# Strassen's seven products for three pairs of token tiles in an attention and mixture-of-experts kernel

## The diff under test

Tiles 0 to 9 keep their products. Tiles 10 to 15 are taken in three pairs. For pairs -1 to 2 of such a pair, the two tiles (rows) and gate and up (columns), each cut in two along the 512 features, make one product of 2x2 blocks, done with seven block products of six matmuls each; pair 3 keeps 12 matmuls for each of its four products. The products are accumulated in PSUM where possible, with copies by ScalarE (seed, keep_s5, keep_sw) and additions by VectorE (add_up_a, add_up_b) between them. Of the weights four block sums for each of the four pairs are needed ("units"): GpSimd makes them from reloaded float32 weights during tiles 3 to 8, ScalarE and VectorE split them, and they are stored in DRAM; the reloads and stores are issued on ScalarE's queue. For each pair of tiles the 16 units are loaded again, 512 KB each, through a ring of six buffers, on SyncE's queue. The sums of activations (sums) are made and turned once for each pair of tiles. To make room, the context of batches 2 and 3 is prepared earlier (tiles 3 to 8), its scaling is moved from GpSimd to ScalarE, x_qT is doubled, and the weight scales of one gate and up pair are made equal (one more reduction in each group). The down product of tile 14 moves to the end, behind the last half pair. A pair of tiles runs its attention products one after the other.

```diff
--- before.py
+++ after.py
...
+    T0 = 10
+    LEAD = T0 - 1
+    SUPERS = (TILES - T0) // 2
+    QUADS = PAIRS
+    HK = KC // 2
+    UNIT = HK * CW
...
+        def units():
+            out = []
+            for s in range(SUPERS):
+                last = s == SUPERS - 1
+                for g in range(QUADS):
+                    q = QUADS * s + g
+                    before = [(4, q - 1)] if g else []
+                    out += before + [(5, q)] if last and g == QUADS - 1 else [(5, q)] + before
+                    out += [(6, q), (7, q)]
+                out += [(4, QUADS * s + QUADS - 1)]
+            return out
+        UNITS = units()
+        T_OF = {5: 0, 6: 1, 7: 2, 4: 3}
+        KINDS = (0, 2, 1, 3)
+        P_FULL = {4: p4_full, 5: p5_full, 6: p6_full, 7: p7_full}
...
+            def load_unit(u):
+                kind, q = UNITS[u]
+                if u < RING:
+                    sp.wait_ge(t_lo_done, T_ALL)
+                    for i in range(3):
+                        sp.wait_ge(t_stored[i], 16 * out_uses(i, T_ALL))
+                else:
+                    was, at = UNITS[u - RING]
+                    sp.wait_ge(P_FULL[was], at + 1)
+                sp.dma_start(pieces[u % RING], t_units[4 * (q % QUADS) + T_OF[kind]]).then_inc(ring_in[u % RING], 16)
...
+            def turn_sums(s):
+                if s == 0:
+                    sp.wait_ge(att_full, KC * T0)
+                else:
+                    sp.wait_ge(p1_full, QUADS * (s - 1) + 1)
+                sp.wait_ge(sums_hi_done, s + 1)
+                sp.dma_start_transpose(sumsT[s % 2][HI], sums16[HI]).then_inc(sumsT_in[HI], 16)
+                sp.wait_ge(sums_lo_done, s + 1)
+                sp.dma_start_transpose(sumsT[s % 2][LO], sums16[LO]).then_inc(sumsT_in[LO], 16)
...
+            def make_unit(n):
+                if n is None:
+                    return
+                q, j = n // 4, n % 4
+                gate, up = stage[0], stage[1]
+                b11, b21, b12, b22 = gate[:, 0:UNIT], gate[:, UNIT:], up[:, 0:UNIT], up[:, UNIT:]
+                if j != 2:
+                    pool.wait_ge(t_in[j], (32 if j == 0 else 16) * (q + 1))
+                wait_at(pool, t_made, n)
+                if j == 0:
+                    nc.gpsimd.tensor_tensor(b11, b12, b11, ALU.subtract).then_inc(t_made, 1)
+                elif j == 1:
+                    nc.gpsimd.tensor_tensor(b12, b22, b12, ALU.subtract).then_inc(t_made, 1)
+                elif j == 2:
+                    nc.gpsimd.tensor_tensor(b22, b22, b11, ALU.subtract).then_inc(t_made, 1)
+                else:
+                    nc.gpsimd.tensor_tensor(b21, b21, b22, ALU.subtract).then_inc(t_made, 1)
...
+            def store_unit(n):
+                act.wait_ge(t_lo_done, n + 1)
+                nc.scalar.dma_start(t_units[4 * (n // 4) + KINDS[n % 4]], t_out[n % 3]).then_inc(t_stored[n % 3], 16)
...
+            def hi_unit(n):
+                if n is None:
+                    return
+                q, j = n // 4, n % 4
+                src = stage[(0, 1, 1, 0)[j]][:, (0, 0, UNIT, UNIT)[j]:][:, 0:UNIT]
+                m = chunk(q - 1)
+                act.wait_ge(t_made, n + 1)
+                wait_scale(act, m)
+                if n % 3 == 2:
+                    act.wait_ge(att_full, KC * NB)
+                elif n < 2:
+                    wait_ready(act, 10)
+                wait_at(act, t_stored[n % 3], 16 * out_uses(n % 3, n))
+                nc.scalar.activation(t_out[n % 3][:, 0:UNIT], src, ACT.Copy, scale=w_scale[:, m:m + 1]
+                                     ).then_inc(t_hi_done, 1)
...
+            def seed(G):
+                g, s = G % QUADS, G // QUADS
+                act.wait_ge(p1_full, G + 1)
+                if g == 0:
+                    act.wait_ge(silu_done, (PAIRS + 1) * T0 + 2 * s)
+                elif g == 1:
+                    act.wait_ge(up_read, (PAIRS + 1) * T0 + 2 * s)
+                else:
+                    act.wait_ge(silu_b, G - 1)
+                nc.scalar.copy((gate_ps, up_ps)[G % 2][1][:], gate_ps[0][:]).then_inc(seeded, 1)
...
+            def keep_s5(G):
+                act.wait_ge(p5_full, G + 1)
+                wait_at(act, part_two[1], G - 1)
+                nc.scalar.copy(s5[G % 2], up_ps[0][:]).then_inc(s5_kept, 1)
...
+            def keep_sw(G):
+                act.wait_ge(p6_full, G + 1)
+                wait_at(act, part_two[0], G)
+                nc.scalar.copy(s_w, (gate_ps, up_ps)[G % 2][1][:]).then_inc(sw_kept, 1)
...
+            def silus_a(G):
+                g, s = G % QUADS, G // QUADS
+                act.wait_ge(p2_full, G + 1)
+                wait_at(act, part_two[0], G)
+                if g == 0:
+                    act.wait_ge(up_read, (PAIRS + 1) * T0 + 2 * s - 1)
+                elif s == SUPERS - 1 and g == QUADS - 1:
+                    act.wait_ge(up_read, use(LAST - 1, PAIRS - 1) + 1)
+                n = chunk(g - 1)
+                nc.scalar.activation(silu[:, 0, :], gate_ps[0][:], ACT.Silu, scale=w_back[:, n:n + 1]
+                                     ).then_inc(silu_a, 1)
...
+            def silus_b(G):
+                g, s = G % QUADS, G // QUADS
+                act.wait_ge(p4_full, G + 1)
+                wait_at(act, part_two[1], G)
+                if g == 0:
+                    act.wait_ge(up_read, (PAIRS + 1) * T0 + 2 * s)
+                n = chunk(g - 1)
+                nc.scalar.activation(silu[:, 1, :], (gate_ps, up_ps)[G % 2][1][:], ACT.Silu, scale=w_back[:, n:n + 1]
+                                     ).then_inc(silu_b, 1)
...
+            def product(ps, s, left, right, start, done):
+                m = 0
+                for k in range(HK):
+                    for a, w in HI_LO:
+                        mm = nc.tensor.matmul(ps[:], left(s, a, k), right(w, k), start=start and m == 0, stop=m == 3 * HK - 1,
+                                              skip_group_check=not start)
+                        m += 1
+                mm.then_inc(done, 1)
...
+            def left_sum(i):
+                return lambda s, h, k: sumsT[s % 2][h][:, HK * i + k, :]
...
+            def weight_block(n, row):
+                return lambda h, k: wgu[:, n - 1, h, HK * row + k, :]
...
+            def p1(G):
+                g, s = G % QUADS, G // QUADS
+                if g == 0:
+                    for h in (HI, LO):
+                        pe.wait_ge(zT_in[h], 16 * (T0 + 2 * s - 1))
+                    pe.wait_ge(silu_done, (PAIRS + 1) * T0 + 2 * s - 1)
+                else:
+                    pe.wait_ge(silu_a, G)
+                if s == SUPERS - 1 and g == QUADS - 1:
+                    pe.wait_ge(silu_done, use(LAST - 1, PAIRS - 1) + 1)
+                product(gate_ps[0], s, a11, weight_block(chunk(g - 1), 0), True, p1_full)
...
+            def p5(G):
+                g, s = G % QUADS, G // QUADS
+                if g == 0:
+                    for h in (HI, LO):
+                        pe.wait_ge(sumsT_in[h], 16 * (s + 1))
+                    pe.wait_ge(up_read, (PAIRS + 1) * T0 + 2 * s - 1)
+                else:
+                    pe.wait_ge(up_a_sum, G)
+                if s == SUPERS - 1 and g == QUADS - 1:
+                    pe.wait_ge(up_read, use(LAST - 1, PAIRS - 1) + 1)
+                product(up_ps[0], s, left_sum(0), unit(5, G), True, p5_full)
...
+            def p6(G):
+                pe.wait_ge(seeded, G + 1)
+                product((gate_ps, up_ps)[G % 2][1], G // QUADS, left_sum(2), unit(6, G), False, p6_full)
...
+            def p2(G):
+                pe.wait_ge(seeded, G + 1)
+                product(gate_ps[0], G // QUADS, a12, weight_block(chunk(G % QUADS - 1), 1), False, p2_full)
...
+            def p3(G):
+                pe.wait_ge(s5_kept, G + 1)
+                product(up_ps[0], G // QUADS, left_sum(3), weight_block(chunk(G % QUADS - 1) + 1, 1), False, p3_full)
...
+            def p7(G):
+                pe.wait_ge(sw_kept, G + 1)
+                product((gate_ps, up_ps)[G % 2][1], G // QUADS, left_sum(1), unit(7, G), False, p7_full)
...
+            def p4(G):
+                g, s = G % QUADS, G // QUADS
+                if g == 0:
+                    for h in (HI, LO):
+                        pe.wait_ge(zT_in[h], 16 * (T0 + 2 * s))
+                pe.wait_ge(up_b_sum, G + 1)
+                product((gate_ps, up_ps)[G % 2][1], s, a22, unit(4, G), False, p4_full)
...
+            def plain(t, j):
+                s, i = (t - T0) // 2, t % 2
+                n, k = chunk(PAIRS - 1) + j, use(t, PAIRS - 1)
+                ready = QUADS * (s + 1) - (1 if t == LAST - 1 else 0)
+                if i == 0:
+                    pe.wait_ge((silu_a, up_a_sum)[j], ready)
+                else:
+                    pe.wait_ge(silu_b, ready - 1 + j)
+                m = 0
+                for kc in range(KC):
+                    for a, w in HI_LO:
```

(241 more changed lines are left out.)

699 lines of the change are left out of this document (518 added, 181 removed).

## The program it belongs to

```python
x = x + xattn(layernorm(x), ctx)          # FP8-rounded x and ctx, one 512x512 product per batch
x = x + ffn(layernorm(x), ...)
# ffn, for 2048 tokens of 512 features, H = 512, I = 256, K = 8, E = 128, TOPK = 4
probs = softmax(xt @ w_router); topk_p, topk_idx = top_k(probs, 4)
topk_w = topk_p / (sum(topk_p) + EPS)
gate = (xt @ w_gate).reshape(T, K, I); up = (xt @ w_up).reshape(T, K, I)
basis = silu(gate) * up
p = amplitudes[..., 0]**2 + amplitudes[..., 1]**2
mix = p / (sum(p, -1) + EPS)
mixed = einsum('tek,tki->tei', mix[topk_idx], basis)
down = einsum('tei,ih->teh', mixed, w_down)
out = einsum('teh,te->th', down, topk_w * expert_scale[topk_idx])
out += silu(xt @ shared_w_gate) * (xt @ shared_w_up) @ shared_w_down
```

## Where the time went without the edit

| | us | share of the span |
|---|---|---|
| profiled execution | 575.0 | |
| its span | 573.2 | |
| TensorE matmul busy | 533.3 | 93% |
| VectorE busy | 397.1 | 69% |
| ScalarE busy | 235.5 | 41% |
| GpSimd busy | 202.3 | 35% |
| DMA queue q1 (38.56 MB) | | 25.8% of 16 engines |

### One profiled run, no edit

How to read it: one execution, slowest core, us unless ns; L and a number is a source line. 1 busy time by engine, 2 the same in 40 slices (tenths; PEclk the granted TensorE clock), 3 DMA queues, 4 the chain that set the end, 5 groups by cost and what they waited for, 6 DMA issues and landing times.

```text
span 573.2 us, 7855 instructions
## 1 busy us (share of the span) xinstructions
PE 533.3 (93%) x2576; PEld 254.2 (44%) x2576; DVE 397.1 (69%) x1123; ACT 235.5 (41%) x345; POOL 202.3 (35%) x236
## 2 busy tenths in 40 slices
PE   0269999989899999999999999999999999999997
PEld 0134444434444444444444444444444444444445
DVE  6998899898875777777574777776664747463322
ACT  4679886427243342433333332423234333423210
POOL 2521153626714134735314134735223141311111
PEclk9999999999999999999999999999999999999999
DMA  8724522022423123222123211223211301111110
GB/s 280 288 92 146 184 92 34 14 48 59 68 58 109 30 48 82 56 55 55 42 52 101 53 42 28 56 55 56 55 38 28 65 27 31 46 27 38 29 38 18
DMA packets 68184, 39.05 MB, mean 68 GB/s; under 512 B 55216, under 2 KB 55984, under 8 KB 68144
## 3 DMA queue, kind: packets, MB, share of 16 engines
q1 hardware_dynamic: 68144, 38.56, 25.8%
HBM read 21.24 MB, written 4.19 MB: 44 GB/s over the span
## 4 chain that ended last, share of the span: by engine, by line
PE 70%; DVE 9%; POOL 3%; issue 3%; ACT 2%; DMA 1%; SPq 1%; DVEq 0%; POOLq 0%; ACTq 0%
PE up L1032 28%; PE gate L1032 28%; PE even L1062 9%; DVE x L1307 2%; PE odd L1014 1%; DVE gate_up L1524 1%; PE even L954 1%; PE odd L954 1%; DVE down_lo L1524 1%; DVE part L1399 1%; DVE ctx_m L1229 1%; ACT down_hi L677 0%; POOL ctx_q L565 0%; POOL hid L603 0%; DVE hid L1391 0%
## 5 line engine op out<-in xcount | busy, mean ns | idle before, releaser
L1032 PE MATMUL gate<-gate_up,zT_hi 128*128 128x512 f16 x592 | 176.1, 379 | 0.4 <-ACT silu L746 0.4
L1032 PE MATMUL up<-gate_up,zT_hi 128*128 128x512 f16 x592 | 176.1, 379 | 0.0
L746 ACT ACTIVATE silu<-gate,w_back 128x512 f32<-128x512 f32 x74 | 50.6, 685 | 183.0 <-PE gate L1032 182.4
L1032 PE MATMUL up<-gate_up,zT_lo 128*128 128x512 f16 x296 | 112.2, 379 | 0.0
L1032 PE MATMUL gate<-gate_up,zT_lo 128*128 128x512 f16 x296 | 112.2, 379 | 0.0
L1032 PEld LDWEIGHTS gate<-gate_up,zT_hi 128*128 128x128 f16 x592 | 57.8, 100 | 66.1 <-ACT silu L746 0.9
L1399 DVE SCALAR_TENSOR_TENSOR part<-up,coef,silu 128x256 f32<-128x256 f32 x126 | 55.0, 478 | 44.0 <-PE up L1032 39.3
L1032 PEld LDWEIGHTS up<-gate_up,zT_hi 128*128 128x128 f16 x592 | 57.1, 98 | 63.3
L606 POOL TENSOR_TENSOR hid<-hid,part 128x256 f32<-128x256 f32 x47 | 34.5, 733 | 133.5 <-DVE part L1399 133.4
L590 POOL TENSOR_TENSOR gain<-var,minus_half 128x1 f32<-128x1 f32 x16 | 8.8, 548 | 130.6 <-DVE neg_mean L1321 130.6
L1032 PEld LDWEIGHTS up<-gate_up,zT_lo 128*128 128x128 f16 x296 | 29.0, 98 | 34.9
(11 more groups left out here) (211 smaller groups left out, 816.1 us busy)
## 6 DMA issues: line engine op xcount, KB each, us to landing
ctx_in<-in_ctx SPq DMA_DIRECT2D x16, 256.0 KB, 4.0
x_in<-in_x SPq DMA_DIRECT2D x16, 256.0 KB, 2.9
out<-y_out SPq DMA_DIRECT2D x15, 256.0 KB, 2.2
stage<-in_L_ffn_w_gate SPq DMA_DIRECT2D x2, 1024.0 KB, 7.9
stage<-in_L_ffn_w_up SPq DMA_DIRECT2D x2, 1024.0 KB, 5.0
stage<-in_L_ffn_shared_w_gate SPq DMA_DIRECT2D x1, 1024.0 KB, 8.1
stage<-in_L_ffn_shared_w_up SPq DMA_DIRECT2D x1, 1024.0 KB, 9.1
ctx_qT<-in_L_ffn_w_up SPq DMA_DIRECT2D x1, 1024.0 KB, 12.7
```

What stands on the lines that cost most here:

```text
L746: nc.scalar.activation(silu[:, k % 2, :], gate_ps[k % 2][:], ACT.Silu, scale=w_back[:, n:n + 1] if t else 1.0 / LN_GAIN).then_inc(silu_don ...
L1032: mm = nc.tensor.matmul(ps[:], zT[a][:, t % 2, kc, :], wgu[:, n - 1 + i, w, kc, :], start=(m == 0), stop=(m == 3 * KC - 1))
```

## A guess before measuring

TensorE was taken to bound the kernel where the change acts. From 575.2 us, 15.6 for fewer matmuls was subtracted and 3.5 added for late handovers and reductions, giving 563.1 us; predicted 563, range 560 to 570.

## On the chip

Run time went up by 4.1%.

The kernel after takes 601.54 us (median of four, 594.12 to 603.23) against 575.25 us (575.04 to 575.52). By the medians it is 26 us slower. The ratio, 1.041 with a 95% interval of 1.032 to 1.051, compares fast runs alone, without the execution of 603.23 us, which counts as slow, and so comes out a little lower. The profiled execution took 600.67 us, its span is 598.8 us.

What follows compares the result with a forecast made beforehand.

Steps and rivals of the forecast that it cites:

- their preparation fits: Tiles 3 to 8: three units a tile fit beside GpSimd's 22.9 and VectorE's 26.8 us busy of 36.
- three splits of 1.3 us a tile: Tiles 3 to 8: VectorE's estimated cost, about 1.3 us a unit, three a tile, beside 26.8 us busy of 36.
- The prices: Tiles 3 to 8: estimates by width, a unit costs GpSimd about 2.5 us and VectorE about 1.3 us.
- bandwidth: Pairs of tiles: unit loads need about 125 GB/s over 67 us, 230 within a quad, under 288.
- the granted clock at 1.00: From tile 5 on: TensorE busy for all of a 36 us stretch at clock 1.00, matmuls 0.216 us each.
- Seventy-two matmuls at 0.216 us: Three pairs of tiles: 48 matmuls become 42 in each of four quads, saving 15.6 us, all on the path.
- 3 us of late handovers: Allowance of 3 us for TensorE's waits, above all around the sums' transposes and quad starts.
- The way to the other side that the forecast named: Unit loads and transposes share one in-order queue; each of 12 quads waits 1.7 us, about 580 us; slower 0.08 overall.
- The allowance of 0.5 us for the added reductions: At the start of the kernel: 0.5 us added to the forecast time for the added reductions.

## Afterwards

### Why the prediction was wrong

The forecast was 563 us, faster with a chance of 0.89; measured were 601.54 us, slower by 26.3.

**The main cause: preparing the units in tiles 3 to 8 makes TensorE wait.** The units are the sixteen block sums of weights. The forecast held that their preparation fits, since the added busy time stayed under the stretch. With the arithmetic of the units alone left out, the kernel took 581.6 us in place of 601.54; with their reloads and stores alone left out 588.95; with neither 578.88. The two overlap: without the arithmetic the traffic is worth only 2.7 us (581.6 - 578.88), without the traffic the arithmetic still 10.1 (588.95 - 578.88). Between the router products of tiles 3 and 10 TensorE was idle for 20.2 us, against 1.2 before, and this stretch grew by 26.0 us.

**The step that failed: busy shares in place of the order of one engine's work.** The forecast added three splits of 1.3 us a tile to VectorE's 26.8 of 36 us and called it room; the 29.3 us measured from 208 to 244 us still look like room. VectorE works in the order of its program, and right ahead of its attention steps now stand four masks of the context that was moved forward. GpSimd's sums of 2.35 us lengthen them (1.78 us for a mask of 0.42). The steps come late, and the down product, which reuses their PSUM bank, waits 2.4 us for them near 207 us and 2.1 near 315. With GpSimd's sums alone left out the kernel took 591.2 us, and these waits fell to 1.5 us and less; with all arithmetic left out they were 0.3 us or less, though the masks stood where they were. With VectorE's splits alone left out it took 592.12 us, but these waits stayed at 2.0 to 2.5 us: what went was a wait of 5.4 us for a transpose, so that this half of the cost is in part a matter of which transfer met which transpose. A further wait of 2.0 us for such a step, at the join to the pairs, stayed in every one of these kernels. The prices were right (1.28 us measured for 1.3, 2.35 for 2.5).

The Trainium skill, in "SBUF — State Buffer", section "SBUF: two separate sides", says that GpSimd and VectorE, the latter with instructions in a two-port mode or with two inputs in SBUF, share one port pair as an exclusive lock (the last case only against a GpSimd instruction that reads SBUF): whichever starts first holds it for its whole instruction, and the other blocks. The trace agrees in its times: the long mask ended 0.3 us behind GpSimd's sum, and with the sums left out it took 0.42 us.

**A second step that was missing: the latency of small transposes beside large transfers in tiles 2 to 8.** The forecast looked at bandwidth, and only among the pairs. The four first reloads were issued on ScalarE's queue within 2 us of the transpose of x_q, which the attention product reads. It took 9.1 us in place of the usual 2.4, and TensorE waited 5.9 us. With these four reloads issued behind its landing, and nothing else changed, it took 3.5 us, the router product of tile 3 came 3.7 us earlier, and the kernel went from 601.54 to 590.35 us. The rest of the 11.2 us came later, where a second wait, of 5.4 us for the transpose of hs_hi, which the down product reads, became one of 2.6 us for VectorE; how one led to the other was not tried.

The Trainium skill, in "DMA: Bandwidth & Descriptors", section "Issuing engines are not separate DMA queues", says that ScalarE's and SyncE's DMAs run on the same sixteen engines and interleave. The trace agrees: the engines were 96% busy from 118 to 125 us while the transpose was under way.

**A third: a wait costs more than its length.** The forecast held the granted clock at 1.00. After the wait of 5.9 us it was 0.60 for 4 us, TensorE on the lower of its two levels (1.2 GHz) most of that time, with matmuls 0.43 us apart in place of 0.216. Such stretches followed other waits too. Of the 26.0 us lost between the router products of tiles 3 and 10, 19.0 are idle time (20.2 - 1.2); the other 7 go mostly to this, since the mean granted clock was 0.97 there, which over 249.5 us is worth some 7 us (an estimate, 0.03 x 249.5).

The Trainium skill, in "TensorE: Matmul & The Clock Gate", Part 1, names 1.2 GHz as the level after idleness. The trace agrees with its 0.60 behind the wait.

**The gain was right in its count and too high in what arrived.** Seventy-two matmuls at 0.216 us are 15.6 us. From the router product of tile 10 on the kernel after is faster by only 4.5 us, and all but two of the six kernels with something left out or moved lie within 1 us of that. The forecast allowed 3 us of late handovers; TensorE's idle time there grew from 1.3 to 10.0 us, 8.7 more. Its parts are single waits, the longest of them in the first seven-product groups and at the end: 1.8 us for the first turned sums of activations, 2.0 for VectorE's addition (which comes behind the router's choice in VectorE's order), 1.8 ahead of the last half pair's sums. The chain of waits shows the first (ctx_in and ctx_qT hold the sums of activations here):

```profile
404.98 3.29 DMA ctx_qT<-ctx_in
408.26 1.28 issue
409.54 1.47 PE up L1566 x6
```

About 0.8 us more stand between TensorE's last matmul and the end (3.4 us against 2.6), and 0.4 us is work that moved across the router product of tile 10: it stands six matmuls earlier in its tile, and four attention matmuls of tile 11 now come ahead of it. The rest, some 1 us, isn't placed.

**The way to the other side that the forecast named was not the one that came.** It feared that unit loads and transposes among the pairs, in one in-order queue, hold each other up. The 48 loads took 4.1 us each in the median, no wait of TensorE in the pairs is put down to one, and from 424 to 460 us TensorE was busy for 35.7 of 36 us at 213 GB/s. The allowance of 0.5 us for the added reductions was not needed: the router product of tile 1 starts at 72.0 us, before at 72.3.

**Even with the preparation left out the change did not pay.** With neither arithmetic nor traffic, the kernel took 578.88 us: 8.5 us lost between the router products of tiles 3 and 10 outweigh the 4.5 us gained. A wait of 3.1 us with a lower clock behind it, hangs on one late transpose of the context, whose cause is open; it makes some 4 of these 8.5 us (an estimate: 3.1 less the 0.9 of the kernel before, and 1.7 for a granted clock of 0.66 over the 5 us from 159 us on). Another 2.0 us is a wait for VectorE at the join to the pairs, ahead of the down product of tile 8. Which of the moved context steps costs what was not tried.

### What to carry to other kernels

Where one engine is busy without a gap, work put beside it is judged by what stands ahead of each result it waits for, in the other engines' own order, and not by their busy shares: here a sum of 2.35 us on GpSimd beside four short masks on VectorE was enough to lose 2 us and more each time. Large transfers want to be issued behind the small transposes that the busy engine waits for, not just on another queue; one such move gave 3.7 us where it was made and 11 us in the whole. A saving of 2.7% by fewer matmuls, with sixteen prepared operands and three extra copies and two additions for each group of seven products, has to be set against each of these first.

### What the runs showed of the hardware

- Short waits of TensorE differ in what follows. Behind the wait of 2.1 us near 313 us the granted clock was 0.62 for 4 us, behind that of 2.0 us near 389 us it stayed at 1.00:

```profile
312.00:315.00 3.00, 0.92 (x6) 0.22 (x4) 2.97 (x8) 0.00 (x0) 2.70 (x2) 1.00 0.00 0
315.00:319.00 4.00, 4.00 (x12) 1.53 (x13) 3.40 (x14) 0.81 (x2) 1.59 (x4) 0.62 0.01 4
389.00:391.50 2.50, 0.49 (x3) 0.11 (x2) 2.08 (x7) 0.00 (x0) 1.05 (x2) 1.00 0.74 168
391.50:396.00 4.50, 4.50 (x22) 2.03 (x21) 2.02 (x9) 1.41 (x2) 1.14 (x3) 1.00 0.00 1
```

- The kernel before repeats within 2 us (574.46 to 576.43 over thirteen executions), the kernel after lies between 594.12 and 603.23. Whether this comes from transfers that meet a transpose in one execution and miss it in another was not tried; with the first four reloads issued later, one such meeting was gone, the router product of tile 3 came 3.7 us earlier and the whole took 11 us less.
- A transpose by DMA that takes 2.4 us (x_q) took 9.1 us beside four loads of 512 KB, and one that takes 2.8 us (hs_hi) took 11.1 us beside two.
- A mask of 128x512 elements on VectorE, 0.42 us alone, took 1.78 us beside a sum of 128x1024 elements on GpSimd (2.36 us), and ended 0.3 us behind it.
